# Half of the query-stacking DMAs of a decoder layer issued by ScalarE in place of SyncE

### What does this kernel compute?

```python
def layernorm(x): return (x - mean(x)) / sqrt(var(x) + 1e-5)

h = layernorm(x)                               # self-attention, softmax over the queries' axis
s = softmax((h @ Wquery) @ (h @ Wkey).T / 16, axis=1)
x = x + einsum('bij,bie->bje', s, h @ Wvalue)

q = heads(layernorm(x) @ Wq + bq)              # cross-attention, 16 heads of 16 channels
k, v = heads(ctx @ Wk + bk), heads(ctx @ Wv + bv)
x = x + concat(softmax(q @ k.T * 0.25) @ v) @ Wo + bo

h = layernorm(x); p = shift_by_one_token(h)    # feed-forward with token mixing
r = sigmoid((mu_r*h + (1-mu_r)*p) @ Wr.T)
u = square(relu((mu_k*h + (1-mu_k)*p) @ Wkf.T))
x = x + r * (u @ Wvf.T)
```

### What was edited?

The four DMAs of `q_stack1` leave SyncE's list and enter ScalarE's list, between `ctxT_hi` and `exp0`. They move the same bytes between the same tiles after the same semaphores.

```diff
 ORDER "sync":
-        den_read1@4 ... rec_read1@4 fetch2@1 q_stack0@2
-        q_stack1@2 fetch5@1 load_c@0 store@5 o_write0@3
+        den_read1@4 ... rec_read1@4 fetch2@1 q_stack0@2
+        fetch5@1 load_c@0 store@5 o_write0@3
 ORDER "scalar":
-        h2T_hi@1 key_take@4 hT_hi@0 act_hi@4 q_hi@1 gT_hi@0 cat_hi0@3 ctxT_hi@0 prepare3@0 exp0@2 exp1@2
+        h2T_hi@1 key_take@4 hT_hi@0 act_hi@4 q_hi@1 gT_hi@0 cat_hi0@3 ctxT_hi@0 q_stack1@1 prepare3@0 exp0@2 exp1@2
         cat_hi1@3 prepare4@0 prepare8@1 exp2@2

 in the scalar block:
+            def stack_queries(b, n):
+                if isinstance(b, int) and b < 2:
+                    act_e.wait_ge(ready_pad, b + 1)
+                act_e.wait_ge(emptied["qT"], uses("qT", b))
+                if some(H * (b - 1)):
+                    act_e.wait_ge(score_filled, H * (b - 1))
+                for i, part in enumerate((0, 0, 1)):
+                    row = SLOT + DK * i
+                    act_e.dma_start(QX[n][row:row + DK, 0:HB, :].bitcast(F32), QS[:, 1, part, :].bitcast(F32)).then_inc(q_stacked, 16)
+                row = SLOT + ROWS
+                act_e.dma_start(QX[n][row:row + 1, :, :].bitcast(F32), KX[0][SLOT:SLOT + HB, 0, :].bitcast(F32)).then_inc(q_stacked, 16)
...
+                    elif name == "q_stack":
+                        stack_queries(b, n)
```

### What does the profiler show before the change?

The page is one execution under the profiler, slowest core; times in us unless marked ns, Lnnn a source line. Parts: engine busy times, 40 slices in busy tenths (PEclk is TensorE's granted clock), DMA queues, the critical chain, the costliest instruction groups (busy, mean ns, idle before and its releaser), DMA issues.

```text
span 635.6 us, 13023 instructions
## 1 busy us (share of the span) xinstructions
PE 527.8 (83%) x4064; PEld 429.7 (68%) x4064; DVE 433.4 (68%) x923; ACT 332.1 (52%) x684; POOL 282.2 (44%) x320
## 2 busy tenths in 40 slices
PE   5566777899989999989799999989998999697643
PEld 4454565777776868677687777777778686566433
DVE  2436866696959696987669696869696959472230
ACT  2413163565666665647375656556665656453511
POOL 8112121355454545354545454554545453533433
PEclk9768798899999999999899999999999999896957
DMA  5435346445464745364545454564656463621200
GB/s 110 105 68 77 67 66 124 84 114 116 102 128 102 128 85 120 91 122 88 101 101 120 91 133 94 114 113 109 118 98 111 100 108 88 111 76 47 61 25 17
DMA packets 74920, 60.85 MB, mean 96 GB/s; under 512 B 16481, under 2 KB 72833, under 8 KB 74881
## 3 DMA queue, kind: packets, MB, share of 16 engines
q1 hardware_dynamic: 74880, 60.36, 46.9%
HBM read 17.57 MB, written 12.85 MB: 48 GB/s over the span
## 4 chain that ended last, share of the span: by engine, by line
PE 36%; DMA 25%; SPq 15%; DVE 9%; issue 9%; ACT 3%; POOL 2%; DVEq 0%; POOLq 0%; ACTq 0%
DMA r_dram<-hrec 12%; PE work L732 10%; SPq L337 9%; PE score L842 6%; PE max L832 6%; PE outb L857 5%; PE tailb L732 5%; DMA QX<-KX 4%; DMA hden<-o_dram 3%; PE work L740 2%; SPq L406 2%; DMA xin<-in_x 2%; DVE mx L993 2%; DVE x L979 1%; DMA o_dram<-OU 1%
## 5 line engine op out<-in xcount | busy, mean ns | idle before, releaser
L993 DVE TENSOR_REDUCE mx<-max 128x2 f32<-128x512 f32 x256 | 169.0, 683 | 27.9 <-PE max L832 25.9
L630 ACT ACTIVATE E<-score 128x512 f32<-128x512 f32 x256 | 140.4, 597 | 42.4 <-PE score L842 41.9
L832 PE MATMUL max<-KX,QX 128*128 128x512 f32 x256 | 105.9, 445 | 18.9 <-issue 7.5
L842 PE MATMUL score<-QX,KX 128*128 128x256 f32 x512 | 95.5, 297 | 8.5 <-ACT E L630 6.3
L842 PEld LDWEIGHTS score<-QX,KX 128*128 128x128 f32 x512 | 80.0, 195 | 20.2 <-ACT E L630 12.5
L832 PEld LDWEIGHTS max<-KX,QX 128*128 128x128 f32 x256 | 46.1, 193 | 47.0 <-issue 28.8
L857 PE MATMUL outb<-E,VX 128*32 128x256 f32 x1024 | 68.3, 385 | 0.0
L478 POOL TENSOR_TENSOR ve<-mv,eps 128x2 f32<-128x2 f32 x48 | 9.8, 204 | 104.1 <-DVE mv L934 103.2
L485 POOL TENSOR_TENSOR V<-v_full,V 128x512 fp32r<-128x512 f32 x16 | 21.3, 1334 | 67.7 <-ACT V L616 67.7
L941 DVE SCALAR_TENSOR_TENSOR h<-x,mv,rs 128x256 f32<-128x256 f32 x64 | 44.8, 740 | 3.0 <-POOL rs L480 3.0
L1008 DVE TENSOR_TENSOR x<-tailb,x1b_late 128x512 f32<-128x512 f32 x16 | 11.1, 692 | 50.5 <-PE tailb L732 50.5
(11 more groups left out here) (117 smaller groups left out, 1114.6 us busy)
## 6 DMA issues: line engine op xcount, KB each, us to landing
KX<-KS SPq DMA_DIRECT2D x96, 128.0 KB, 3.9
QX<-QS SPq DMA_DIRECT2D x96, 128.0 KB
o_dram<-OU SPq DMA_DIRECT2D x32, 256.0 KB, 2.5
xin<-in_x SPq DMA_DIRECT2D x16, 256.0 KB, 4.2
x1b_late<-x1b SPq DMA_DIRECT2D x16, 256.0 KB, 3.9
OD<-o_dram SPq DMA_DIRECT2D x32, 128.0 KB
OR<-r_dram SPq DMA_DIRECT2D x32, 128.0 KB
out<-ff SPq DMA_DIRECT2D x16, 256.0 KB, 2.8
```

The costliest lines, as they stand in the source:

```text
L630: act_e.activation(E[:, h % PB, :], scoreb[h % 2][:, :], ACT.Exp, scale=HEAD_SCALE).then_inc(exp_done, 1)
L832: ins = pe.matmul(max_bank(name)[:, :], QX[n][:, i, tile(t)], KX[n][:, i:H:HB, :], start=True, stop=True)
L842: ins = pe.matmul(scoreb[h % 2][:, T * t:T * (t + 1)], KX[n][:, h, tile(t)], QX[n][:, h % HB, :], start=True, stop=True)
L993: dve.tensor_reduce(mx[:, t, i:H:HB], max_bank(name)[:, :].rearrange("p (h k) -> p h k", h=2), AX.X, ALU.max).then_inc(max_taken, 1)
```

### How fast was the old version?

| | before |
|---|---|
| median of three runs | 637.87 us (635.41 to 642.12) |
| profiled execution, its own time | 637.36 us |
| its span in the profile | 635.6 us |
| mean granted TensorE clock | 0.934 |
| TensorE matmul, busy | 527.8 us (83%) |
| VectorE, busy | 433.4 us (68%) |
| ScalarE, busy | 332.1 us (52%) |
| GpSimd, busy | 282.2 us (44%) |
| chain that ended last, TensorE | 36% |
| chain, transfers | 25% |
| chain, SyncE's queue | 15% |

### Did it help?

The edit cost 2.3% of the run time.

The median of four runs is 653.31 us (650.44 to 655.39), before it is 637.12 us over four runs. The ratio is 1.0234 (95% interval 1.0191 to 1.0277): slower by 2.3%.

A forecast was written before the change was run, and what follows sets the result against it. No single engine was taken to bound the kernel; TensorE's fixed order sets the pace around the change. A 1.7 us wait less 0.43 us saved gave 20 us over 16 passes, cut to 15: 653 us, range 634 to 667.

The forecast's parts named there:

- An issue costs ScalarE what it costs SyncE: Before the exponential of head 0: each moved issue takes ScalarE SyncE's time, three of 0.604 us and one of 0.697 us.
- The wait of about 1.7 us before the scores of head 2: TensorE would wait about 1.7 us a pass there, as head 0's exponential ends near 387.9 in place of 385.4.
- The saving of 0.43 us a pass: Before the first maxima product, TensorE's wait for the last stacked row goes: 6.9 us in all over 16 passes.
- an earlier landing: Query transfers landing sooner would remove TensorE's wait for the last stacked row before the maxima, 0.43 us a pass.
- SyncE idles elsewhere in the pass, so its freed time buys little by itself: On SyncE: the 2.51 us a pass of issues taken from it would gain little by itself.
- Later waits for VectorE and for the reciprocals swallow some: Later in the pass, these waits absorb part of the cost, so three quarters of 20 us is taken: 15 us.
- the sum: Over the loop: 1.7 us of wait less 0.43 us saved, given as 1.25 us a pass, 20 us over 16 passes.
- The reading of the order: TensorE's fixed order: scores of heads 2 and 3 need head 0's exponential; six more heads' work precedes the first maxima product.
- The rival that ScalarE's issues might be far cheaper: ScalarE issues in a small fraction of SyncE's time, heads keep pace: 631 us; faster by over 1% was given 0.15.
- The rival that SyncE's changed order costs the time: Raised with the experiments: the new order delays the chain through the reciprocals, a good part of the cost; no chance given.
- The rival that the second queue costs it: Raised with the experiments: the second DMA queue slows landings, a good part of the cost; no chance given.

### Why was the prediction right in its sum, and which terms were not?

The main cause of the slowdown is that the four issues hold ScalarE for 2.61 us a pass right before the exponential of head 0, for which TensorE's next scores wait. That exponential starts 2.52 us later after the copy ahead of it (3.02 us in place of 0.50), and TensorE's waits of scores for exponentials rise from 6.3 to 26.0 us. Ordered by the distance between those two starts, the runs make one row: 0.50 us, ratio 1 (before); 1.57 us, 1.0025 (two of the four issues on ScalarE); 2.12 us, 1.0106 (six idle copies there, no DMA moved); 3.02 us, 1.0234 (the change); 3.08 us, 1.0178 with an interval of 1.0071 to 1.0286 (idle copies of about the change's length); 4.00 us, 1.0439 (longer idle copies). A straight line between the idle copies of 2.12 and 4.00 us gives, as an estimate, 1.0106 + 0.48 x 0.0333 = 1.0265 at the change's 3.02 us; the change measured 1.0234 (1.0191 to 1.0277). By this estimate the delay alone is enough for the whole cost.

Point by point:

- "An issue costs ScalarE what it costs SyncE", called an assumption: it held, 0.632 and 0.710 us against 0.616 and 0.697.
- The wait of about 1.7 us before the scores of head 2: it measured 1.59 us in the pass after that answers to the one read, and 1.35 to 1.76 us in eleven of the sixteen passes. Taken for all sixteen it was too large: 1.7 x 16 is 27.2 us, and TensorE's waits for exponentials grew by 19.7 us.
- The saving of 0.43 us a pass, from 6.9 us of waits for the last stacked row: mis-sized. The kernel before held another 7.5 us of waits at the same maxima products under the name "issue". With the four issues left out altogether both vanish, so both belonged to the stacking. The two together fell from 14.4 to 3.5 us, 10.9 us or 0.68 us a pass. The reason given, an earlier landing, is not needed for it: with idle copies on ScalarE and all transfers still on SyncE, the same waits fell to 3.7 us (copies of about the change's length) and 2.2 us (longer ones), as TensorE arrives later.
- "SyncE idles elsewhere in the pass, so its freed time buys little by itself": this undersold it where ScalarE is on time. With the four issues on no engine and ScalarE on time the kernel took 617.15 us, 2.8% less, which is about 1.1 us a pass and an upper bound, as the transfers are gone too. With ScalarE late it bought nothing (1.0439 with the four transfers on SyncE, 1.0449 without).
- "Later waits for VectorE and for the reciprocals swallow some", the step that took the sum from 20 to 15 us: this failed. The wait for the last maxima before they are turned did not shrink, 13.0 to 13.7 us. In its place four differences lead from the sum (27.2 - 6.9, or 20.3 us) to the 15.8 us by which the span grew: 7.5 us less of waits for exponentials (19.7 for 27.2), 4.0 us more saved before the maxima (10.9 for 6.9), matmuls busy 5.0 us longer, and 2.0 us of other idle time. Together they are -4.5 us, close to the 5 us that were taken off. The direction and the main cost were reasoned rightly; that 653 us fell on the measured 653.31 us is luck.
- The reading of the order had two slips that do not enter the sum: the scores of head 3 wait for the exponential of head 1, not of head 0, and seven heads' scores or products, not six, stand between those of head 3 and the first maxima product.

The 5.0 us go with TensorE's clock. From 100 to 545 us the granted clock was 0.98 in the mean before and 0.97 after; with idle copies that put 4.00 us between the two starts it was 0.96, and 0.95 when the four transfers were left out beside them. One pass of the kernel after shows the fall, in stretches around and right after the wait of 1.59 us (us, busy time and instructions of TensorE's matmuls and weight loads, VectorE, ScalarE and GpSimd, granted clock, DMA share, GB/s):

```profile
396.00:399.70 3.70, 2.14 (x17) 1.93 (x16) 2.65 (x6) 1.01 (x3) 1.29 (x2) 1.00 0.84 152
399.70:402.50 2.80, 2.77 (x14) 2.58 (x15) 0.11 (x1) 1.74 (x4) 1.95 (x3) 0.66 1.16 123
402.50:403.90 1.40, 1.40 (x8) 1.40 (x8) 0.00 (x0) 0.58 (x2) 1.25 (x2) 0.50 1.22 130
```

TensorE was busy 2.14 of 3.70 us at the full clock, 2.4 GHz. In the next stretch it was granted 0.66 in the mean and in the last 0.50, which is 1.2 GHz. The product of the values (12 matmuls) took 2.73 us there, 1.59 us at the same place in the kernel before. This happened in some passes, not in all. That the wait is what brought the clock down is read from this order and from the means above; no run tested it by itself.

The rival that ScalarE's issues might be far cheaper (631 us) is out by the first point. The rival that SyncE's changed order costs the time is out: with SyncE in that order and the four issues nowhere, the kernel took 617.15 us, ratio 0.9722. The rival that the second queue costs it is out as the main cause: with two of the four still on ScalarE's queue the kernel took 639.35 us, ratio 1.0025, and idle copies slowed it with every transfer on SyncE's queue. A smaller share of the second queue is not excluded: the idle copies of about the change's length gave 1.0178, 0.6 percentage points under the change, from two runs and with an interval that reaches from 1.0071 to 1.0286. No run issued the four transfers on a second queue without holding ScalarE up.

The Trainium skill, "DMA: Bandwidth & Descriptors", section "Issuing engines are not separate DMA queues", says that transfers of all issuers share the same 16 engines, and that issuing from several only saves the sequencer time of issuing, "which is usually small relative to the DMA itself". The traces agree for a single issue: the last of the four held SyncE's queue for 0.70 us and landed 3.7 us after its issue in the pass read before the change. But four in a row held ScalarE for 2.61 us a pass, and that is not small where the next result is awaited.

The loss is not spread evenly. Counted from one issue of the maxima's rows to the next, the three passes from 179 to 291 us took 36.6, 37.4 and 37.6 us after and 32.7, 33.9 and 34.0 us before, which is 11.0 of the 15.8 us. In them TensorE waited 6.2 us in all for the last maxima, 1.2 us before, behind VectorE's wait for the denominators' transfer (7.2 us in place of 1.9). So the waits for VectorE and the reciprocals, which the forecast had swallowing part of the cost, added to it here. One such place in the kernel after:

```profile
213.91 0.25 DVE L1016 RECIPROCAL hrec<-hden 128x16 f32<-128x16 f32 x1 [4.14 <-DMA hden<-o_dram]
...
214.76 0.39 PE L833 MATMUL max<-ident,mx 128*16 128x128 f32 x2 [3.63 <-DVE mx L1008]
```

The clock fell here too: 0.95 granted in place of 1.00, and matmuls busy 95.1 us in place of 91.3. With idle copies and all transfers on SyncE the same three passes took 39.6, 39.0 and 37.0 us (4.00 us between the two starts) and 37.2, 38.7 and 37.1 us (3.08 us, in the execution of 658.98 us), so the unevenness comes with the delay and needs no second queue. Why these passes and not others was not tried.

### What carries over to other kernels?

An issue is work of the engine that makes it, though the profile does not count it as busy: price it by the queue's rows (0.6 to 0.7 us each here) and look at what stands next in that engine's order. An engine that is busy half the time can have little room at a spot where another engine waits for its very next result; two issues fitted there, four did not. Waits named "issue" next to a named wait of the same line may have the same releaser, so add them up before pricing what a change can save.

### What did the runs show of the hardware that was not expected?

Copies of 128x256 on ScalarE ran closer together than their length tells: each row shows 0.41 us, yet six took 1.94 us, about 0.31 us apart. Copies of 64x256 on alternating halves of the partitions took 3.82 us for nine, 0.43 us apart, so nine of half the height took longer than nine of full height at that spacing would:

```profile
186.85 3.82 ACT L630 ACTIVATE spare<-bv_r 64x256 bf16<-64x256 f32 x9
```

The sequence did not overlap there; why was not tried.
